# Softmax row sums in a fused attention and expert kernel: GpSimd adds the four diagonal blocks, VectorE inverts the sums in a form turned by 32x32 blocks

## The chip, the cores and the metric

The kernel runs on one core of a Trainium2 chip. The metric is the device time of one launch in microseconds (us). Shown with it are the times of three runs and one profiled execution, whose trace gives every duration below.

## The reference

The input is 4 sequences of 2048 rows of 512 numbers, fp32. Each row is normalised (`xn`). Then come two branches, and their product is added to the input:

```python
x = L0_attn_x
xn = _layernorm(x, axis=-1)
s = _L0_attn_ref(xn, L0_attn_W_qkv, L0_attn_W_out)
g = _silu(_L0_ffn_ref(xn, L0_ffn_router_w, L0_ffn_router_b, L0_ffn_we_gate, L0_ffn_we_up, L0_ffn_we_down))
x = x + s * g
```

`s` is causal attention with 16 heads of 32 columns, rotary positions and softmax over the keys. `g` is a mixture of 8 experts, two of them chosen for each row. The change lies in the attention alone, in the sums by which the softmax divides:

```python
scores = jnp.where(causal[None, None], scores, -jnp.inf)
attn = jax.nn.softmax(scores, axis=-1)
o = jnp.einsum('bhqk,bhkd->bhqd', attn, v)
```

## The kernel before, in words

The program runs five stages one after the other: `project`, `route`, `attend`, `experts` and `combine`. The change is in `attend` (L784) and in the plan that sets its order, `AttentionPlan` (L630).

**Tiling.** `attend` works in 16 iterations, each for one sequence and a quad of 4 heads. The 2048 queries are cut into 4 chunks of 512 (`c` is 0 to 3), the keys into blocks of 128 (`kb`). Attention is causal, so chunk `c` needs the blocks 0 to 4c+3. The first 4c are full: all 512 queries see them. The last four are diagonal blocks, and of these block `d` concerns the last 512, 384, 256 or 128 queries. A pair (chunk, block) is a round; the rounds of an iteration are numbered 0 to 39, and the chunks begin at rounds 0, 4, 12 and 24.

**What a round holds.** TensorE forms the scores of a key block transposed, keys on the partitions, for each of the 4 heads (T, L1071; a diagonal block has a mask matmul, L1069, ahead of it). ScalarE takes the exponential from PSUM into one of 16 buffers `probsT` (L1015), which hold four rounds. One round later TensorE multiplies them with the values, the four heads side by side in four strips of 32 columns of the array, and gathers this in `o_psum` (V, L1081). The other stream, S (L1048), gives the same scores with queries on the partitions, 19 rounds ahead of their use; VectorE takes row maxima of them (L966), and at the end of each chunk's S stream it forms and turns the negative maxima (four small instructions, L973 to L986), which SyncE's queue then stores into the query operand (step W).

**The sums (Z, L1101).** The sum over the keys of each query and head is a matmul of the probabilities with ones into `z_psum`, again with four heads in four strips. Full blocks come in pairs: GpSimd adds the two blocks (step A, L913, 128x512 for each head), and TensorE multiplies the pair's sum. Each of the four diagonal blocks is multiplied by itself, with 512, 384, 256 and 128 columns, one round after its T. So a chunk has 2c groups of pairs and four groups of diagonals; a group is four matmuls, one for each head, and each stands in the trace as two records.

**After a chunk.** ScalarE copies `o_psum` (Co, L1021) and `z_psum` (Cz, L1025) out, in the second round of the next chunk. VectorE inverts the 512 columns of the copied sums in four parts, one in each of four rounds (R, L991). In the sixth round GpSimd multiplies the output with the inverses (O, L920), and SyncE's queue stores it (U).

**What sets the order.** Each engine's program is the plan's list, sorted by (round, slot): T and S of a round alternate in slots 0 to 3.5, V has slot 4, Z slot 5, and `due` (L653) gives each Z group its round. Every engine carries out its part in that order, and semaphores hold it back where data or buffers are missing: T waits for a free one of three `t_psum` banks, S for one of three `s_psum` banks, the exponential for a `probsT` buffer whose V and Z (or pair sum) are done (L1008 to L1012). GpSimd's list also holds step X: in rounds 0, 10, 20 and 30 it loads a tile of 128 rows of `xn` (L925, L926), three rounds on it scatters them to the experts' rows in DRAM (L936, two indirect transfers, and a third of zero rows, L941, for the first tile), and later it waits until they are done.

```python
            due += [(self.base[c] + 2 * m + 1 + 3, 0, ("pair", c, m)) for m in range(2 * c)]
            due += [(self.base[c] + TPC * c + d + 1, 1, ("diag", c, d)) for d in range(TPC)]
```

## Time and profile before

| what | value |
|---|---|
| median of 3 runs | 4672.67 us (4665.74 to 4673.44) |
| the profiled execution: its own time | 4669.02 us |
| its span, first to last instruction | 4667.3 us |
| mean granted TensorE clock | 0.977 of full speed |
| `attend`'s steady part: first to last Z matmul | 782.4 to 3062.9 us |

An execution's time is its span and 1.7 us around it. Busy time is the union of an engine's instructions. Matmuls are pipelined and their ends are modelled, so TensorE's busy share says little; the starts of its instructions, in order of time, say more. "Idle before" is the time in which an engine stood still ahead of an instruction, and the name behind the arrow is the work whose end was the last that the profile knows of.

### The profile page before, as it was taken

What the parts mean: (1) busy time and instruction counts of PE and PEld (TensorE: products, weight loads), DVE (VectorE), ACT (ScalarE), POOL (GpSimd) and SP (SyncE); (2) the same over time, 40 slices, a digit from 0 to 9 for tenths busy, and PEclk for the clock granted to TensorE, in tenths of its full rate; (3) what the DMA queues carried; (4) which work ended last, traced back from release to release, by engine and by line L of the source; (5) the groups of instructions that cost most, each with busy time, mean ns of one, the idle gap of its engine ahead of it and who ended that gap; (6) DMA issues with size and microseconds to landing.
All of it is one profiled execution on the core that took longest, in us unless ns stands there. A gap on an engine that the chain in (4) does not pass through costs nothing. (4 is left out here: it accounts for less than half of the span.)

```text
span 4667.3 us, 94861 instructions
## 1 busy us (share of the span) xinstructions
PE 4459.6 (96%) x28444; PEld 2942.3 (63%) x28444; DVE 3034.0 (65%) x5340; ACT 2416.8 (52%) x4831; POOL 1867.9 (40%) x1752
## 2 busy tenths in 40 slices
PE   7999977999999999999999999979999999999898
PEld 5777753445444454444444444459999999999633
DVE  4555547777776776776777777536666666666465
ACT  2222221555555555555555555556666666666411
POOL 2333342564545654555545556421111111111353
PEclk9999996999999999999999999989999999999899
DMA  4555555224333133432333322147777777777797
GB/s 175 183 184 188 189 174 116 68 70 96 94 94 85 54 89 92 94 87 61 84 94 89 94 72 66 40 165 234 234 236 234 237 235 235 234 236 237 238 333 268
DMA packets 365137, 710.37 MB, mean 152 GB/s; under 512 B 37456, under 2 KB 70352, under 8 KB 358480
## 3 DMA queue, kind: packets, MB, share of 16 engines
q1 hardware_dynamic: 292544, 529.74, 39.4%
q0 software_dynamic: 26880, 88.10, 5.6%
q10 hardware_dynamic: 45456, 89.14, 5.1%
q8 instruction: 157, 2.57, 0.2%
q14 instruction: 100, 0.82, 0.1%
HBM read 495.05 MB, written 210.76 MB: 151 GB/s over the span
## 5 line engine op out<-in xcount | busy, mean ns | idle before, releaser
L966 DVE TENSOR_REDUCE attend_piece_max<-attend_s_psum 128x1 f32<-128x512 f32 (+3 forms) x2560 | 1422.7, 602 | 596.1 <-PE attend_s_psum L1048 579.4
L1015 ACT ACTIVATE attend_probsT<-attend_t_psum 128x512 f32<-128x512 f32 (+3 forms) x2560 | 1269.9, 536 | 1038.0 <-PE attend_t_psum L1071 1001.6
L913 POOL TENSOR_TENSOR attend_prob_pairs<-attend_probsT 128x512 f32<-128x512 f32 x768 | 961.1, 1279 | 531.7 <-ACT attend_probsT L1015 530.9
L1071 PE MATMUL attend_t_psum<-attend_operands_q_rows,attend_operands_k_rows 98*128 98x512 f32 (+3 forms) x2560 | 1054.8, 414 | 11.3 <-issue 7.4
L1048 PE MATMUL attend_s_psum<-attend_operands_k_rows,attend_operands_q_rows 96*128 96x512 f32 (+3 forms) x2560 | 1041.2, 410 | 12.2 <-ACT attend_probsT L1015 10.1
L1194 DVE TENSOR_TENSOR experts_weights_part<-experts_raw,experts_weights_part 128x512 fp32r<-128x512 f32 x876 | 629.8, 751 | 158.9 <-ACT experts_weights_part L1189 141.8
L1071 PEld LDWEIGHTS attend_t_psum<-attend_operands_q_rows,attend_operands_k_rows 98*128 98x128 f32 x2560 | 499.2, 195 | 312.5 <-ACT attend_probsT L1015 183.2
L1216 POOL TENSOR_TENSOR experts_hidden_part<-experts_hidden,experts_hidden_part 128x256 fp32r<-128x256 f32 x288 | 235.4, 817 | 1074.6 <-ACT experts_hidden_part L1258 1074.6
L1081 PE MATMUL attend_o_psum<-attend_probsT,attend_operands_v_blocks 128*32 128x512 f32 (+3 forms) x5120 | 603.5, 543 | 3.3 <-issue 1.7
L1048 PEld LDWEIGHTS attend_s_psum<-attend_operands_k_rows,attend_operands_q_rows 96*128 96x128 f32 x2560 | 511.0, 200 | 73.8 <-DVE attend_piece_max L966 44.5
L1189 ACT ACTIVATE experts_weights_part<-experts_raw 128x512 fp32r<-128x512 f32 x876 | 506.2, 618 | 21.9 <-DMA experts_raw<-in_wg 20.8
L1301 PE MATMUL experts_gate_psum<-experts_xT_part,experts_weights_part 128*128 128x256 f32 x3456 | 467.7, 285 | 1.6 <-DVE experts_xT_part L1205 1.6
L1301 PE MATMUL experts_up_psum<-experts_xT_part,experts_weights_part 128*128 128x256 f32 x3456 | 462.0, 283 | 0.0
L1301 PEld LDWEIGHTS experts_gate_psum<-experts_xT_part,experts_weights_part 128*128 128x128 f32 x3456 | 439.5, 192 | 7.5 <-issue 2.0
L1301 PEld LDWEIGHTS experts_up_psum<-experts_xT_part,experts_weights_part 128*128 128x128 f32 x3456 | 435.8, 192 | 0.0
L1315 PE MATMUL experts_y_psum<-experts_weights_part,experts_hidden_part 128*128 128x512 f32 x1728 | 405.3, 390 | 0.0
L422 PE MATMUL project_qk_half<-project_xT_part,project_w_part 128*128 128x512 f32 x1536 | 375.8, 398 | 0.0
L1315 PEld LDWEIGHTS experts_y_psum<-experts_weights_part,experts_hidden_part 128*128 128x128 f32 x1728 | 319.8, 188 | 63.4
L1232 DVE TENSOR_TENSOR experts_hidden<-experts_up_psum,experts_gate 128x256 f32<-128x256 f32 x288 | 120.0, 417 | 333.3 <-ACT experts_gate L1254 333.3
L422 PEld LDWEIGHTS project_qk_half<-project_xT_part,project_w_part 128*128 128x128 f32 x1536 | 283.8, 188 | 64.6
L1069 PEld LDWEIGHTS attend_t_psum<-attend_operands_maskT,end_operands_identity_bf 128*128 128x128 bf16 x1024 | 99.8, 97 | 292.9 <-issue 174.0
L991 DVE RECIPROCAL attend_z_sum<-attend_z_sum 128x128 f32<-128x128 f32 x256 | 240.3, 941 | 55.8 <-ACT attend_z_sum L1025 55.8
(132 smaller groups left out, 4281.3 us busy)
## 6 DMA issues: line engine op xcount, KB each, us to landing
experts_raw<-in_wg SPq DMA_DIRECT2D x73, 1024.0 KB, 5.2
experts_raw<-in_wu SPq DMA_DIRECT2D x73, 1024.0 KB, 5.2
experts_raw<-in_wd SPq DMA_DIRECT2D x73, 1024.0 KB, 6.2
attend_operands_k_rows<-kT_parts SPq DMA_DIRECT2D x48, 1024.0 KB, 13.0
attend_operands_q_rows<-qT_parts SPq DMA_DIRECT2D x192, 256.0 KB, 4.8
experts_x_rows<-sorted_rows SPq DMA_DIRECT2D x73, 512.0 KB, 7.4
expert_rows<-experts_y_rows ACTq DMA_DIRECT2D x72, 512.0 KB, 7.6
qT_parts<-project_rotated_part SPq DMA_DIRECT2D x128, 256.0 KB
```

Source lines behind the costliest of these rows:

```text
L422: last = nc.tensor.matmul(qkp[2 * (r % 2) + h][:, :], w[w2][:, k, col:col + P], xT[n][a][:, k, :], start=m == 0, stop=m == 3 * KD - 1)
L913: nc.gpsimd.tensor_tensor(pair[:, mine % AR, :], pt[:, a % PR, :], pt[:, b % PR, :], ALU.add)\
L966: nc.vector.tensor_reduce(mx[:, s, h, t, piece:piece + 1], s_ps[i % SU][:, 0:w], AX, ALU.max).then_inc(s_used, 1)
L991: nc.vector.reciprocal(zf[:, n % 2, cols], zf[:, n % 2, cols]).then_inc(inverted, 1)
L1015: nc.scalar.activation(pt[:, i % PR, 0:w], t_ps[i % TR][:, 0:w], ACT.Exp, scale=SCALE)\
L1048: last = nc.tensor.matmul(dst[:, 0:w], qt[c][0:KQ, h, t * P:(t + 1) * P], kt[par][0:KQ, h, piece * CH:piece * CH + w], start=piece < c, st ...
L1071: nc.tensor.matmul(dst[:, 0:CH - off], kt[par][0:KM, k, kb * P:(kb + 1) * P], qt[c][0:KM, k, off:CH], start=not diag, stop=True, skip_grou ...
L1081: last = nc.tensor.matmul(o_ps[h * DH:(h + 1) * DH, off:CH], vt[par][:, kb, h * DH:(h + 1) * DH], pt[:, (n * QUAD + h) % PR, 0:CH - off], ...
L1189: nc.scalar.activation(wp[n][0][:, m, k, :], raw[:, m, k, :], ACT.Copy).then_inc(w_hi, 1)
L1194: nc.vector.tensor_tensor(wp[n][1][:, m, k, :], raw[:, m, k, :], wp[n][0][:, m, k, :].bitcast(f32), ALU.subtract).then_inc(w_lo, 1)
L1301: last = nc.tensor.matmul(dst[:, 0:BLK], wp[n][w2][:, m, k, f * P:(f + 1) * P], xT[n][a][:, k, :], start=s == 0, stop=s == 3 * KD - 1)
L1315: last = nc.tensor.matmul(yps[t][:, :], hp[n][a][:, k, t * P:(t + 1) * P], wp[n][w2][:, 2, k, :], start=k == 0 and s == 0, stop=k == KD - ...
```

## The change

GpSimd adds up the last three diagonal blocks and the last 384 columns of the first one, in three steps for each head: 384, 256 and 128 columns, in place in one buffer of `prob_sums`. TensorE multiplies this sum with ones as one group of 384 columns (`tri`), in the second round of the next chunk; what is left of the first diagonal block, its first 128 columns, is a group of its own (`head`). The pairs stay as they were (`sum`, TOGETHER is 2 for each chunk). The exponential waits for the steps of the sum that read its buffer, and for `head`.

The copy Cz on ScalarE goes. VectorE reads `z_psum` itself, in the third round of the next chunk: a transpose by 32x32 blocks brings the sums, which are alike in the 32 rows of a head, into a form whose column 0 of each block holds 32 sums in 32 partitions. It inverts 128x16 numbers instead of 128x512, and a second transpose, of a broadcast input, turns them back (both in the fourth round). O and U move from the sixth round to the fifth.

```diff
-            due += [(self.base[c] + 2 * m + 1 + 3, 0, ("pair", c, m)) for m in range(2 * c)]
-            due += [(self.base[c] + TPC * c + d + 1, 1, ("diag", c, d)) for d in range(TPC)]
+            base, tri, size = self.base[c], TPC * c, TOGETHER[c]
+            for kb in range(0, tri, size):
+                group = ("sum", c, kb, size)
+                due.append((base + kb + size + 2, 0, group))
+                adds += [(base + kb + step + 2, group, step) for step in range(size - 1)]
+            due += [(base + tri + (1 if c else 2), 1, ("head", c, tri, 1)),
+                    (base + tri + TPC + 1, 2, ("tri", c, tri, TPC))]
+            adds += [(base + tri + step + 2, ("tri", c, tri, TPC), step) for step in range(TPC - 1)]
...
-        for p, (_, c, m) in enumerate(self.pairs):
+        for n, (r, _, _) in enumerate(adds):
             for h in range(QUAD):
-                put(self.base[c] + 2 * m + 2, h + 0.5, "A", p, h)
+                put(r, h + 0.5, "A", n, h)
...
-            put(end + 1, 2.5, "Cz", c)
-            for k, (r, slot) in enumerate(((1, 3.55), (2, 3.55), (3, 3.55), (4, 3.55))):
-                put(end + r, slot, "R", c, k)
-            put(end + 5, 3.7, "O", c)
-            put(end + 5, 3.8, "U", c)
+            for k, r in enumerate((2, 3, 3)):
+                put(end + r, 0.05 if k == 0 else 3.55, "R", c, k)
+            put(end + 4, 3.7, "O", c)
+            put(end + 4, 3.8, "U", c)
...
+                        if step == 0:
+                            before = bank_before(rank, AR // QUAD, len(p.summed))
+                            back = own if before >= 0 else own - 1
+                            reached(pool, z_done, back * NZ + p.groups.index(p.summed[before]) + 1)
                         else:
-                            group = p.groups.index(p.pairs[(before + NA) // QUAD])
-                            reached(pool, z_done, (own - 1) * NZ + group + 1)
-                        nc.gpsimd.tensor_tensor(pair[:, mine % AR, :], pt[:, a % PR, :], pt[:, b % PR, :], ALU.add)\
-                            .then_inc(paired, 1)
+                            earlier = p.adds.index((group, step - 1))
+                            pool.wait_ge(added, own * NA + earlier * QUAD + k + 1)
+                        w = CH if what == "sum" else (TPC - 1 - step) * P
+                        dst = sums_of[:, (rank * QUAD + k) % AR, 0 if what == "sum" else step * P:][:, 0:w]
+                        first = dst if step else pt[:, a % PR, CH - w:CH]
+                        nc.gpsimd.tensor_tensor(dst, first, pt[:, b % PR, 0:w], ALU.add).then_inc(added, 1)
...
-                        dve.wait_ge(z_cp, own * CPB + n + 1)
-                        cols = slice(k * P, (k + 1) * P)
-                        nc.vector.reciprocal(zf[:, n % 2, cols], zf[:, n % 2, cols]).then_inc(inverted, 1)
+                        if k == 0:
+                            dve.wait_ge(z_done, own * NZ + p.groups.index(("tri", n, TPC * n, TPC)) + 1)
+                            nc.vector.transpose(zt[:, :, :].rearrange("p b j -> p (b j)"), z_ps[:, :])\
+                                .then_inc(z_cp, 1)
+                        elif k == 1:
+                            dve.wait_ge(z_cp, own * CPB + n + 1)
+                            nc.vector.reciprocal(zr[:, :], zt[:, :, 0]).then_inc(inverted, 1)
+                        else:
+                            dve.wait_ge(inverted, own * CPB + n + 1)
+
+                            reached(dve, ot_done, own * CPB + n - 1)
+                            nc.vector.transpose(zf[:, n % 2, :].rearrange("p (b j) -> p b j", j=DH),
+                                                zr[:, :].rearrange("p (b o) -> p b o", o=1)
+                                                .to_broadcast([P, CH // DH, DH])).then_inc(z_back, 1)
...
-                        if p.pair_of(r) is None:
-                            reached(act, z_done, back * NZ + p.group_of(r) + 1)
-                        else:
-                            reached(act, paired, back * NA + p.pair_of(r) * QUAD + k + 1)
+                        reached(act, added, back * NA + p.add_of(r) * QUAD + k + 1)
+                        if p.head_of(r) is not None:
+                            reached(act, z_done, back * NZ + p.head_of(r) + 1)
...
-                    elif kind == "Cz":
-                        act.wait_ge(z_done, own * NZ + 1 + max(
-                            g for g, group in enumerate(p.groups) if group[1] == n))
-                        nc.scalar.activation(zf[:, n % 2, :], z_ps[:, :], ACT.Copy).then_inc(z_cp, 1)
...
-                        if what == "pair":
-                            mine = p.pairs.index(p.groups[n]) * QUAD
-                            pe.wait_ge(paired, own * NA + mine + QUAD)
+                        if what != "head":
+                            pe.wait_ge(added, own * NA + (p.add_after(p.groups[n]) + 1) * QUAD)
+                            rank = p.summed.index(p.groups[n])
                         for h in range(QUAD):
-                            if what == "pair":
-                                off, src = 0, pair[:, (mine + h) % AR, :]
+                            if what == "head":
+                                lo, hi, src = 0, P, pt[:, ((p.base[c] + TPC * c) * QUAD + h) % PR, :]
                             else:
-                                off = m * P
-                                src = pt[:, ((p.base[c] + TPC * c + m) * QUAD + h) % PR, :]
-                            last = nc.tensor.matmul(z_ps[h * DH:(h + 1) * DH, off:CH], ones[:, :],
-                                                    src[:, 0:CH - off], start=first, stop=final,
+                                lo, hi, src = (0 if what == "sum" else P), CH, sums_of[:, (rank * QUAD + h) % AR, :]
+                            last = nc.tensor.matmul(z_ps[h * DH:(h + 1) * DH, lo:hi], ones[:, :],
+                                                    src[:, 0:hi - lo], start=first, stop=final,
                                                     skip_group_check=True)
```

`bank_before` is the helper at L779: the group that used the same buffer last.

## Rows read from the trace of the kernel before

**Rows 1.** The page: busy time and share of the span of each engine.

```profile
PE 4459.6 (96%) x28444; PEld 2942.3 (63%) x28444; DVE 3034.0 (65%) x5340; ACT 2416.8 (52%) x4831; POOL 1867.9 (40%) x1752
```

**Rows 2.** Busy time by stretch, one iteration of attend: stretch, length, engines, clock, DMA.

```profile
core 0: us, PE busy (x) PEld busy (x) DVE busy (x) ACT busy (x) POOL busy (x), PEclk, DMA share, GB/s
2498.00:2641.00 143.00, 142.24 (x997) 70.49 (x997) 105.45 (x194) 83.10 (x170) 77.20 (x70) 1.00 0.36 86
```

**Rows 3.** Timeline of TensorE, chunk 0's last rounds: start, length, instruction, idle before.

```profile
1503.59 0.85 PE L1081 MATMUL attend_o_psum<-attend_probsT,attend_operands_v_blocks 128*32 128x384 f32 x8
...
1506.98 0.64 PE L1081 MATMUL attend_o_psum<-attend_probsT,attend_operands_v_blocks 128*32 128x256 f32 x8
1507.43 0.61 PE L1101 MATMUL attend_z_psum<-attend_probsT,attend_operands_ones 128*32 128x256 f32 x8
...
1510.56 0.43 PE L1081 MATMUL attend_o_psum<-attend_probsT,attend_operands_v_blocks 128*32 128x128 f32 x8
...
1512.65 0.39 PE L1071 MATMUL attend_t_psum<-attend_operands_q_rows,attend_operands_k_rows 98*128 98x512 f32 x1
1513.77 0.50 PE L1048 MATMUL attend_s_psum<-attend_operands_k_rows,attend_operands_q_rows 96*128 96x512 f32 x1 [0.72 <-ACT attend_probsT L1015]
1514.20 1.06 PE L1081 MATMUL attend_o_psum<-attend_probsT,attend_operands_v_blocks 128*32 128x512 f32 x8
1515.20 0.50 PE L1071 MATMUL attend_t_psum<-attend_operands_q_rows,attend_operands_k_rows 98*128 98x512 f32 x1
```

**Rows 4.** Timeline of TensorE, a round of chunk 1 with a Z of 512 columns.

```profile
1527.96 1.07 PE L1081 MATMUL attend_o_psum<-attend_probsT,attend_operands_v_blocks 128*32 128x512 f32 x8
1528.84 1.04 PE L1101 MATMUL attend_z_psum<-attend_probsT,attend_operands_ones 128*32 128x512 f32 x8
1529.82 0.23 PE L1069 MATMUL attend_t_psum<-attend_operands_maskT,end_operands_identity_bf 128*128 128x128 bf16 x1
```

**Rows 5.** Groups by shape, two diagonal Z groups: count, busy us, mean ns, idle before.

```profile
L1101 PE MATMUL attend_z_psum<-attend_probsT,attend_operands_ones 128*32 128x512 f32 x512 | 69.4, 615 | 0.0
...
L1101 PE MATMUL attend_z_psum<-attend_probsT,attend_operands_ones 128*32 128x256 f32 x512 | 39.4, 379 | 0.0
```

**Rows 6.** Waits of 14 iterations (925 to 2927 us): total us, times, longest.

```profile
PE attend_s_psum L1048 <- ACT attend_probsT L1015: 10.1, 14, 0.7
```

**Rows 7.** Timeline of VectorE over the end of chunk 0.

```profile
1508.94 2.42 DVE L966 TENSOR_REDUCE attend_piece_max<-attend_s_psum 128x1 f32<-128x512 f32 x4
1511.40 0.20 DVE L973 TENSOR_REDUCE attend_row_max<-attend_piece_max 128x16 f32<-128x48 f32 x1
...
1512.26 0.91 DVE L991 RECIPROCAL attend_z_sum<-attend_z_sum 128x128 f32<-128x128 f32 x1
1513.09 2.42 DVE L966 TENSOR_REDUCE attend_piece_max<-attend_s_psum 128x1 f32<-128x512 f32 x4
```

**Rows 8.** Groups by shape: inversions, the small transpose, the copy of the sums.

```profile
L991 DVE RECIPROCAL attend_z_sum<-attend_z_sum 128x128 f32<-128x128 f32 x256 | 240.3, 941 | 55.8 <-ACT attend_z_sum L1025 55.8
...
L986 DVE STREAM_TRANSPOSE attend_neg_max_turned<-attend_neg_max_parts 128x32 f32<-128x32 f32 x64 | 13.6, 212 | 6.6
...
L1025 ACT ACTIVATE attend_z_sum<-attend_z_psum 128x512 f32<-128x512 f32 x64 | 39.9, 624 | 0.0
```

**Rows 9.** Groups by shape on GpSimd: adds of 512 and 256 columns, a tiny copy, scatters.

```profile
L913 POOL TENSOR_TENSOR attend_prob_pairs<-attend_probsT 128x512 f32<-128x512 f32 x768 | 961.1, 1279 | 531.7 <-ACT attend_probsT L1015 530.9
...
L1216 POOL TENSOR_TENSOR experts_hidden_part<-experts_hidden,experts_hidden_part 128x256 fp32r<-128x256 f32 x288 | 235.4, 817 | 1074.6 <-ACT experts_hidden_part L1258 1074.6
...
L936 POOL DMA_INDIRECT sorted_rows<-attend_xn_tile,attend_row_index x128 | 129.7, 1014 | 149.1 <-DMA attend_xn_tile<-xn_rows 123.6 <-issue 24.9 <-PE attend_z_psum L1101 0.3
...
L926 POOL COPY attend_row_index<-kept_pos 128x2 int32 x56 | 11.2, 200 | 0.0
```

**Rows 10.** Timeline of GpSimd over the same stretch as rows 7 and after it.

```profile
1513.43 1.27 POOL L920 TENSOR_TENSOR attend_attn_out<-attend_o_sum,attend_z_sum 128x512 f32<-128x512 f32 x1 [28.55 <-ACT attend_o_sum L1021]
1514.66 10.00 POOL L913 TENSOR_TENSOR attend_prob_pairs<-attend_probsT 128x512 f32<-128x512 f32 x8
```

More of the change, by code:

```diff
@@ L650, in __init__ @@
         NR = self.NR
[L653 removed]
+        due, adds = [], []
         for c in range(CPB):
[L655 to L656 removed]
+            base, tri, size = self.base[c], TPC * c, TOGETHER[c]
[6 more added lines that the diff above has]
+            adds += [(base + tri + step + 2, ("tri", c, tri, TPC), step) for step in range(TPC - 1)]
         due.sort(key=lambda g: (g[0], g[1]))
@@ L659, in __init__ @@
         self.NZ = len(self.groups)
-        self.pairs = [g for g in self.groups if g[0] == "pair"]
-        self.NA = len(self.pairs) * QUAD
+        adds.sort(key=lambda g: g[0])
+        self.adds = [g[1:] for g in adds]
+        self.NA = len(self.adds) * QUAD
+        self.summed = [g for g in self.groups if g[0] != "head"]
         at = {}
@@ L704, in part, with add_of, head_of, add_after @@
         return [item for item in self.body if item[1] in kept]
-    def group_of(self, r):
+    def add_of(self, r):
         c, kb = self.rounds[r]
-        full = kb < TPC * c
-        return self.groups.index(("pair", c, kb // 2) if full else ("diag", c, kb - TPC * c))
-    def pair_of(self, r):
+        group = next(g for g in self.summed if g[1] == c and g[2] <= kb < g[2] + g[3])
+        return self.adds.index((group, max(0, kb - group[2] - 1)))
+    def head_of(self, r):
         c, kb = self.rounds[r]
-        return self.pairs.index(("pair", c, kb // 2)) if kb < TPC * c else None
+        return self.groups.index(("head", c, kb, 1)) if kb == TPC * c else None
+    def add_after(self, group):
+        return max(n for n, (g, _) in enumerate(self.adds) if g == group)
 class AttentionOperands:
@@ L806, in attend @@
         pt = sb("probsT", [P, PR, CH], f32)
-        pair = sb("prob_pairs", [P, AR, CH], f32)
+        sums_of = sb("prob_sums", [P, AR, CH], f32)
         of = sb("o_sum", [P, 2, CH], f32)
-        zf = sb("z_sum", [P, 2, CH], f32)
+        zt = sb("z_turned", [P, CH // DH, DH], f32)
+        zr = sb("z_inverse_turned", [P, CH // DH], f32)
+        zf = sb("z_inverse", [P, 2, CH], f32)
         ot = sb("attn_out", [P, 2, CH], f32)
@@ L899, in run @@
                     if kind == "A":
-                        _, c, m = p.pairs[n]
-                        r = p.base[c] + 2 * m
+                        group, step = p.adds[n]
+                        what, c, kb, _ = group
+                        r = p.base[c] + kb + step
                         a, b = r * QUAD + k, (r + 1) * QUAD + k
-                        mine = n * QUAD + k
+                        rank = p.summed.index(group)
                         pool.wait_ge(t_used, own * NTB + b + 1)
-                        before = mine - AR
-                        if before >= 0:
-                            group = p.groups.index(p.pairs[before // QUAD])
-                            pool.wait_ge(z_done, own * NZ + group + 1)
-                        else:
-                            group = p.groups.index(p.pairs[(before + NA) // QUAD])
-                            reached(pool, z_done, (own - 1) * NZ + group + 1)
-                        nc.gpsimd.tensor_tensor(pair[:, mine % AR, :], pt[:, a % PR, :], pt[:, b % PR, :], ALU.add)\
-                            .then_inc(paired, 1)
+                        if step == 0:
+                            before = bank_before(rank, AR // QUAD, len(p.summed))
+                            back = own if before >= 0 else own - 1
+                            reached(pool, z_done, back * NZ + p.groups.index(p.summed[before]) + 1)
+                        else:
+                            earlier = p.adds.index((group, step - 1))
[4 more added lines that the diff above has]
+                        nc.gpsimd.tensor_tensor(dst, first, pt[:, b % PR, 0:w], ALU.add).then_inc(added, 1)
                     elif kind == "O":
                         pool.wait_ge(o_cp, own * CPB + n + 1)
-                        pool.wait_ge(inverted, (own * CPB + n + 1) * 4)
+                        pool.wait_ge(z_back, own * CPB + n + 1)
                         reached(pool, ot_out[n % 2], (own * 2 + n // 2) * 16)
@@ L1086, in run @@
                     elif kind == "Z":
-                        what, c, m = p.groups[n]
+                        what, c, _, _ = p.groups[n]
                         first = n == 0 or p.groups[n - 1][1] != c
```

7 lines of the change are left out of this document (4 added, 3 removed).

## The prediction, written before the change was run

> **What bounds the kernel now.** I began with the busy times of the page [rows 1]: TensorE is busy for 96% of the span, VectorE for 65%, ScalarE for 52%, GpSimd for 40%. A busy TensorE need not be the limit, since the ends of its instructions are modelled, so I went on to the busy times of one iteration of attend [rows 2]: in 143 us VectorE works 105, ScalarE 83, GpSimd 77, at full clock. Nothing but TensorE can set the iteration as a whole; the other engines can do so only in single rounds. The timeline of TensorE then shows what its time is made of. In a round without a Z group the next T starts 1.00 us after V (the V at 1514.20 [rows 3]). In a round with a Z of 512 columns, Z starts 0.88 us after V, and T 0.98 us after that [rows 4]. So the stretch behind the last group is the same, and the Z group costs its whole 0.88 us: nothing hides it. Z matmuls are on the path.
>
> One stall stands out. In the last round of chunk 0 the fourth S starts 0.72 us after TensorE had ended (the row of 1513.77 [rows 3]), and the waits have it once in every iteration (14 times in 14 iterations, 10.1 us [rows 6]). They put it down to ScalarE, but VectorE's timeline explains it better [rows 7]: the row-maximum instructions and one inversion stand between two bursts of reductions, the next burst starts at 1513.09, its first reduction ends 0.6 us later (2.42 for four), at 1513.7, and that frees the bank which the S at 1513.77 needs.
>
> **The change, part by part.** *TensorE.* Per chunk the diagonal groups had 512, 384, 256 and 128 columns; now there is one of 384 (the sum) and one of 128 (the head). These two are moved; what goes is one group of 512 and one of 256. By the spacing from V to Z they cost 0.88 us [rows 4] and 0.45 us (1506.98 to 1507.43 [rows 3]): 1.33 us. With 4 chunks and 16 iterations that is 64 x 1.33 = 85 us. The other way to cost it, the union of their busy time, gives 69.4 + 39.4 = 109 us [rows 5]; that counts tails which the next instructions overlap, so I take 85 and keep 109 as an end.
>
> *VectorE.* Four inversions of 941 ns go [rows 8], 3.8 us per chunk. Two transposes of 512 columns and an inversion of 16 columns come. The trace has no such transpose. Its nearest row is the 32-column one, 212 ns [rows 8]. The low end is the pace of the reductions, 0.60 us for 512 columns [rows 7]; the high end is 16 times the small one, 3.4 us. I take the small one and 480 more columns at the reductions' pace, 0.21 + 0.57 = 0.78 us, because most of a 32-column instruction is a fixed part (a reduction of 16x48 numbers to 16 takes 0.20 [rows 7]). The short inversion lies between an eighth of 941 ns and the whole, 0.12 to 0.94 us; I take 0.3. Sum 1.9 us, so VectorE saves about 1.9 us per chunk. That is off the path except at the stall: without the inversion the burst at 1513.09 starts some 0.8 us earlier. TensorE arrives earlier too there (the 128-column group in that round is gone), so of the 0.72 us I count 0.5 as gained, between 0 and 0.72: 16 x 0.5 = 8 us.
>
> *A new wait on VectorE.* The first transpose stands at the head of the third round of the next chunk and waits for the sum's matmuls, the last work of TensorE's second round. Queued behind it are that round's four reductions, and for those TensorE's S waits. T and S together take about 0.47 us of TensorE, so the fourth S, which needs the first bank again, comes 1.65 us into the burst. A transpose of t us lets the first reduction end at about t + 0.7: no stall up to t of 0.95. I price it at nothing, and the cover is the third bank.
>
> *ScalarE.* The copy of 0.62 us goes [rows 8]. ScalarE has 60 us of idle time in an iteration [rows 2]; nothing. Its exponentials now wait for adds instead of Z groups; these are due a round or more ahead of the buffer's reuse, so nothing again.
>
> *GpSimd.* Twelve adds per chunk come, four of 384, 256 and 128 columns each. The trace has 1279 ns for 512 columns, 817 ns for 256 in another stage, and 200 ns for an instruction with almost no data [rows 9]. On a line from 200 to 1279 they take 1.01, 0.74 and 0.47 us; the ends are pure proportion (0.96, 0.64, 0.32) and no saving at all (1.25 each, as eight in a row take 10.00 us [rows 10]). Four of each, back to back: 3.9 + 2.85 + 1.75 = 8.5 us per chunk, 34 us per iteration: GpSimd goes from 77 to 111 us of some 137. Off the path if the sum is ready when TensorE wants it. The tightest place is chunk 0, where the scatters (two or three of 1.01 us, with gaps up to 3.9 us [rows 9]) stand in the middle of the second step: 12.4 us for the chain. TensorE's starts of V [rows 3] (1503.59, 1506.98, 1510.56, 1514.20) span 10.6 us, after the change about 9.0 (less a 384 group made 128, a 256, a 128 and the stall); with the round ahead, in which step one can begin, and the V in front of the sum, 3.3 + 9.0 + 0.9 = 13.2 us. So some 0.8 us are left there, and more in the other chunks. Behind the adds in GpSimd's list stand the scatters, the product O and the next pair's adds; the pair has two more rounds before its Z.
>
> *Moved steps.* O and the store U come one round earlier. On GpSimd O passes nothing. On SyncE's queue the store of chunk 3 (round 4 of the next iteration) now stands ahead of chunk 2's eight stores of row maxima (W, round 5), and can hold them back until O is done, some 2 us; these rows are needed in round 12, over 20 us later, so nothing. The first Z of a chunk waits for VectorE's transpose in place of ScalarE's copy; in chunk 0 (the head, end of the third round) about a V and a burst lie between, in other chunks more.
>
> **The sum.** 85 + 8 = 93 us, against the profiled execution's own time of 4669.0 us (1.7 us over its span): 4576 us. The median of the three runs shown is 3.7 us above that execution, 0.08%, and the three lie within 0.17%; a measurement of this kernel can tell about 0.2% from no change. I give 4576.
>
> **The rivals.**
>
> *VectorE pays the transposes (the other side).* If a transpose of 512 columns costs like 16 small ones, 3.4 us, TensorE stalls by t - 0.95 = 2.45 us at the first, and as much at the second, a round later: 64 x 4.9 = 314 us, 4890 us. It eats the whole gain from t = 1.68 us on (2 x 64 x 0.73 = 93). Against it: the 32-column row lies only some 10 ns above a 48-number reduction. Chance 0.05.
>
> *VectorE's pace becomes the floor of the narrow rounds.* The rounds with a V of 256 or 128 columns get shorter. From V to V the last one took 3.64 us [rows 3]; less the stall and the 128 group (half of 0.45) that leaves 2.7, while four reductions need 2.42 us, and the row maxima 0.9 more at some ends of streams. If the floor is reached, a chunk loses about 0.45 us of the gain (29 us) and the stall stays (8 us): 4613 us. For it: both numbers are near each other; against it: three banks and the longer rounds around them. Chance 0.12.
>
> *The sum comes late in chunk 0.* If the chain takes 2 us more than the 0.8 us of room, TensorE stands at the sum's matmuls in every iteration: 16 x 2 = 32 us, 4608 us. Were a narrow add as slow as a wide one, every chunk would be late; the 817 ns for 256 columns speak against that. Chance 0.07.
>
> *GpSimd's adds and VectorE's row maxima shut each other out.* In the end of chunk 0 GpSimd stood idle for 28.55 us before 1513.43 [rows 10], so the row maxima of 1511.40 to 1512.26 met no add. After the change the second and third step run there, and a VectorE instruction that waited for one running add of up to 1.01 us would put this onto the stall: 16 x 0.6 = 10 us, up to 16 us, 4586 to 4592 us. The Trainium skill (SBUF — State Buffer, section SBUF: two separate sides) has such a rule: a GpSimd instruction and a VectorE one with two SBUF inputs or in a two-port mode take a shared pair of ports as an exclusive lock, and the later one waits for the whole of the earlier. One of the row-maximum instructions has two SBUF inputs (L981); by that rule it would be 4586 or more, and no row shown here bears it out or refutes it. Chance 0.12.
>
> **How the numbers follow.** My forecast has the rest, 0.64, with a range of its own from 4549 (109 + 11 us gained) to 4592. The 80% range goes from 4553 to 4615: it takes in the lock, the floor and the late sum, leaves out the transpose rival and the last bit of the low end. Faster by over 0.2%: all but the first rival and a rest of 0.01, 0.94; no change 0.01; slower 0.05.
>
> **What would show it right or wrong.** Right: Z records of 128, 384 and 512 columns alone, 64 x 4 matmuls fewer at 512 and at 256; the iteration falls from 143 to about 137 us, with TensorE still at over 97% of it; the wait of S once per iteration is 0.2 us or gone; the new transposes take 0.6 to 1.0 us; GpSimd's busy time in an iteration is 105 to 115 us; TensorE waits for adds at the sum for under 1 us per iteration. The prediction is wrong if TensorE idles ahead of the sum's matmuls or of S in the third and fourth rounds of a chunk, if the transposes exceed 1.7 us, or if rounds with a narrow V don't shrink.

## The result, and the profile after

| what | before | after |
|---|---|---|
| median of 7 runs | 4672.67 us (4663.79 to 4675.61) | 4686.36 us (4683.53 to 4692.84) |
| profiled execution, its span | 4669.02, 4667.3 us | 4686.36, 4684.7 us |
| mean granted TensorE clock | 0.977 | 0.967 |

The ratio is 1.0046, with a 95% interval of 1.0037 to 1.0056; the two medians alone give 1.0029. So the change made the kernel slower by 0.3 to 0.5%, where 2% faster was forecast. The page's busy times answer to [rows 1]:

```profile
PE 4396.5 (94%) x27420; PEld 2916.6 (62%) x27420; DVE 3010.8 (64%) x5276; ACT 2385.7 (51%) x4767; POOL 2400.9 (51%) x2520
```

TensorE is busy for 63 us less and has 1024 records fewer, and still the program takes longer; so the question is where TensorE waits. The busy times of two iterations (columns as in [rows 2]), the first one and one that starts later:

```profile
782.30:919.50 137.20, 136.74 (x923) 68.14 (x922) 96.75 (x185) 80.02 (x165) 107.86 (x116) 0.99 0.23 61
925.00:1070.00 145.00, 138.62 (x933) 68.78 (x933) 104.09 (x190) 80.77 (x166) 110.94 (x119) 0.98 0.33 84
```

The first iteration takes the 137 us that were forecast. The others take some 145, and TensorE stands still for 6.4 us of them. The waits of 14 iterations, in the columns of [rows 6]:

```profile
PE attend_s_psum L1077 <- DVE attend_piece_max L989: 88.4, 21, 6.3
...
ACT attend_probsT L1048 <- POOL attend_prob_sums L937: 29.1, 25, 1.3
...
PEld attend_z_psum L1129 <- POOL attend_prob_sums L937: 13.6, 55, 0.3
```

The stall of S, 0.72 us before, has become 6.3 us. The adds are not late: the sum's matmuls wait for them for 13.6 us in 14 iterations, 0.3 us at most. ScalarE's exponentials wait for them for 29.1 us, and for as long (29.6 us) in the first experiment below, which is fast. VectorE over the end of chunk 0, the stretch of [rows 7]:

```profile
1507.54 0.71 DVE L1023 STREAM_TRANSPOSE attend_z_inverse<-attend_z_inverse_turned 128x512 f32<-128x512 f32 x1
1508.18 2.45 DVE L989 TENSOR_REDUCE attend_piece_max<-attend_s_psum 128x1 f32<-128x512 f32 x4
1510.66 0.20 DVE L996 TENSOR_REDUCE attend_row_max<-attend_piece_max 128x16 f32<-128x48 f32 x1
1510.90 5.76 DVE L1002 TENSOR_SCALAR attend_neg_max_parts<-attend_row_max 128x16 fp32r<-128x16 f32 x1
1516.69 0.18 DVE L1004 SCALAR_TENSOR_TENSOR attend_neg_max_parts<-attend_row_max,attend_neg_max_parts 128x16 fp32r<-128x16 f32 x1
...
1517.11 2.46 DVE L989 TENSOR_REDUCE attend_piece_max<-attend_s_psum 128x1 f32<-128x512 f32 x4
```

GpSimd in the same stretch, to be laid beside [rows 10]:

```profile
1506.73 3.77 POOL L937 TENSOR_TENSOR attend_prob_sums<-attend_prob_sums,attend_probsT 128x256 f32<-128x256 f32 x7
1510.47 1.28 POOL L943 TENSOR_TENSOR attend_attn_out<-attend_o_sum,attend_z_inverse 128x512 f32<-128x512 f32 x1
1511.71 4.91 POOL L937 TENSOR_TENSOR attend_prob_sums<-attend_probsT 128x512 f32<-128x512 f32 x4
```

And TensorE, as in [rows 3], where the V at 1518.56 is the one of 1514.20:

```profile
1509.33 0.42 PE L1110 MATMUL attend_o_psum<-attend_probsT,attend_operands_v_blocks 128*32 128x128 f32 x8
...
1517.83 0.80 PE L1077 MATMUL attend_s_psum<-attend_operands_k_rows,attend_operands_q_rows 96*128 96x512 f32 x1 [6.23 <-DVE attend_piece_max L989]
1518.56 1.94 PE L1110 MATMUL attend_o_psum<-attend_probsT,attend_operands_v_blocks 128*32 128x512 f32 x8
1520.27 1.51 PE L1129 MATMUL attend_z_psum<-attend_prob_sums,attend_operands_ones 128*32 128x384 f32 x8
```

Read the three together. The negation of chunk 2's row maxima (L1002), 128x16 numbers, takes 5.76 us. It is issued at 1510.90, while GpSimd's product O runs, and ends at 1516.66; the last of the four adds behind O ends at 1516.62. GpSimd has no gap in between. The reductions queue behind the negation, S waits for them, and from V to V this round takes 9.23 us (3.64 before). Over the whole run, that line by duration (min/median/max) shows how rare such a case is:

```profile
L1002 DVE TENSOR_SCALAR attend_neg_max_parts<-attend_row_max x64: 174/175/5780, 740.6 to 3026.7; 128x16 fp32r<-128x16 f32 x64
```

It is long 15 times, once in each iteration but the first, where no O of an earlier iteration precedes the adds. A second loss follows, in the busy times by stretch:

```profile
1506.00:1511.00 5.00, 5.00 (x35) 2.76 (x35) 4.81 (x11) 3.32 (x7) 4.97 (x9) 1.00 0.99 211
1511.60:1517.80 6.20, 0.00 (x0) 0.00 (x0) 6.06 (x5) 1.18 (x3) 5.02 (x5) 0.78 1.06 313
1517.80:1519.00 1.20, 1.17 (x5) 0.49 (x9) 1.20 (x3) 0.00 (x0) 0.00 (x0) 0.50 1.24 296
1519.00:1521.60 2.60, 2.60 (x16) 0.40 (x8) 0.57 (x1) 0.00 (x0) 0.00 (x0) 0.50 1.07 187
1521.60:1524.00 2.40, 2.40 (x16) 1.66 (x16) 2.15 (x4) 1.68 (x4) 0.00 (x0) 0.94 0.77 199
```

The granted clock falls from full (2.4 GHz) while TensorE idles and is 0.50, the 1.2 GHz level, up to about 1521.6 after work has resumed: V takes 1.94 us instead of 1.06. The next round, into which the change moves the sum's matmuls, takes 5.3 us here (1518.56 to 1523.86) and 6.3 in every second iteration, 5.8 on the mean; in the first experiment below, where S ahead of it stalls for 0.7 us at most, it takes 3.7. Together the two rounds cost 145.0 - 137.1 = 7.9 us (137.1 is an iteration of that experiment) in 15 iterations, 118 us; 4686 - 118 = 4568.

Why was there a gap before? O waited for the fourth inversion, which stood on VectorE behind these very row maxima: inversion at 1512.26 [rows 7], O at 1513.43 after 28.55 us of idle time [rows 10]. The turned inversion is due one round sooner and is done at 1508.25 (the second transpose, L1023 above) instead of 1513.17, so O now waits for nothing and fills the space between the sum's last step and the pair's adds.

### The profile page after: what moved, and what is told of

It reads as the page before. It is cut to its first block and busy times, and to the rows that moved or that the text cites. A ratio compares the mean times of both kernels' runs of the same rounds, so it can differ in the third digit from the quotient of the medians.

```text
span 4684.7 us, 95249 instructions
## 1 busy us (share of the span) xinstructions
PE 4396.5 (94%) x27420; PEld 2916.6 (62%) x27420; DVE 3010.8 (64%) x5276; ACT 2385.7 (51%) x4767; POOL 2400.9 (51%) x2520
## 5 line engine op out<-in xcount | busy, mean ns | idle before, releaser
L937 POOL TENSOR_TENSOR attend_prob_sums<-attend_probsT 128x512 f32<-128x512 f32 (+1 forms) x1024 | 1210.1, 1209 | 542.1 <-ACT attend_probsT L1048 541.1
L1110 PE MATMUL attend_o_psum<-attend_probsT,attend_operands_v_blocks 128*32 128x512 f32 (+3 forms) x5120 | 614.7, 553 | 3.2 <-ACT attend_o_sum L1054 3.0
L937 POOL TENSOR_TENSOR attend_prob_sums<-attend_prob_sums,attend_probsT 128x256 f32<-128x256 f32 (+1 forms) x512 | 287.4, 593 | 8.5 <-ACT attend_probsT L1048 6.4
L312 POOL TENSOR_TENSOR project_rotated<-project_rope_products 128x512 f32<-128x512 f32 x64 | 82.8, 1294 | 369.4 <-DVE project_rope_products L288 282.5
```

The costliest lines, as they stand in the source:

```text
L937: nc.gpsimd.tensor_tensor(dst, first, pt[:, b % PR, 0:w], ALU.add).then_inc(added, 1)
L1110: last = nc.tensor.matmul(o_ps[h * DH:(h + 1) * DH, off:CH], vt[par][:, kb, h * DH:(h + 1) * DH], pt[:, (n * QUAD + h) % PR, 0:CH - off], ...
```

## The experiments

The theory: while GpSimd works without a gap, certain VectorE instructions are kept out until its run ends. Rivals: the negation is slow for a reason of its own (its data, its wait); only one instruction form is affected; the new adds or the turned inversion alone are what costs.

**A gap ahead of O.** O of chunk 3 waits until the next iteration's row maxima of chunk 2 are negated.

```diff
                         pool.wait_ge(z_back, own * CPB + n + 1)
+                        if n == CPB - 1 and not (isinstance(own, int) and own == NIT - 1):
+                            pool.wait_ge(m_hi, (own + 1) * CPB + 3)
```

> The changed kernel, in which GpSimd waits for VectorE's negation (L1002) of the row maxima of chunk 2 before it begins the product O of chunk 3; nothing is left out. Theory (the negation is shut out for as long as GpSimd works without a gap): the negation takes 0.2 us in all 64 cases, the fourth S behind it stalls for 0.5 us or less, an iteration takes 137 to 138 us in place of 145, and the time is 4686 - 15 x 7.7 = about 4570 us. Rival (the 5.8 us come from something else at that place, such as the transfers that SyncE's queue has in flight there): the negation still takes 5.7 us and the time stays within 10 us of 4686. Rival (the sum of the diagonal blocks is late, GpSimd being short of time): holding GpSimd back by 0.5 to 1 us makes it later still, 4690 to 4705 us.

Measured: 4572.42 us (4568.16 to 4578.65), ratio 0.9807 (0.9788 to 0.9826). One added wait turns the loss into the forecast gain. The negation by duration, and an iteration:

```profile
L1004 DVE TENSOR_SCALAR attend_neg_max_parts<-attend_row_max x64: 174/174/176, 740.7 to 2908.0; 128x16 fp32r<-128x16 f32 x64
```

```profile
1605.30:1742.40 137.10, 136.29 (x929) 68.14 (x928) 97.89 (x189) 80.37 (x165) 110.67 (x119) 1.00 0.35 88
```

**The gap one instruction later, and three later.** The same wait stands ahead of chunk 1's first add, or of its third.

```diff
+                        if (what, c, kb, k) == ("sum", 1, 0, 0):      # third add: (..., 2)
+                            pool.wait_ge(m_hi, own * CPB + 3)
```

> The same wait, placed behind O: GpSimd waits before the first add of chunk 1's first pair, so the negation meets O alone. Theory: it ends when O ends, so it takes 0.85 us (1511.74 - 1510.90 of the changed kernel's trace) in place of 5.76; the stall of S is about 1.3 us, the clock stays full, and the time is some 15 x 1 us over that of the wait ahead of O, about 4585 us. If one GpSimd instruction alone could shut it out, and not a run of them, the changed kernel would already have shown 0.85 us. Rival (something else): 5.7 us and 4686.

> The same wait, placed between the second and the third of the four adds of that pair. Theory: the negation takes what is left of O and two adds, 0.85 + 2 x 1.22 = 3.3 us, so the stall is some 3.8 us and the time about 4570 + 15 x 3.8 = 4625 us, up to 4640 if the clock falls in the stall. Rival (something else): 5.7 us and 4686.

One execution of each: 4587.3 and 4646.92 us. The negation's line, of the first and of the second:

```profile
L1004 DVE TENSOR_SCALAR attend_neg_max_parts<-attend_row_max x64: 174/174/902, 743.0 to 2930.9; 128x16 fp32r<-128x16 f32 x64
```

```profile
L1004 DVE TENSOR_SCALAR attend_neg_max_parts<-attend_row_max x64: 174/174/3327, 739.2 to 2986.2; 128x16 fp32r<-128x16 f32 x64
```

The negation ends where the gap is put: 0.90, 3.33 and, with no gap, 5.78 us. So at this place it waits for GpSimd's run and not for one instruction of it: with no gap it lets four ends of an instruction pass. With the gap after O, S loses at most 1.4 us; with the later one 3.8 us, and the clock drops again (0.52 in the stretch behind), which together took 7 us more than the upper end of what I expected.

**The negation as a reduction.** One SBUF input, no elementwise form; the difference behind it (two SBUF inputs) stays.

```diff
-                        nc.vector.tensor_scalar(high, top, -1.0, None, ALU.mult).then_inc(m_hi, 1)
+                        nc.vector.tensor_reduce(high, mx[:, s, :, :, 0:c + 1], AX, ALU.max, negate=True).then_inc(m_hi, 1)
```

> The changed kernel with the negation done by a reduction (a maximum with the sign changed) in place of the tensor-scalar instruction; GpSimd is as in the changed kernel. The next instruction of the chain (L1004) reads two tensors from SBUF. Theory one (only the mode in which the tensor-scalar form reads and writes through two ports is shut out): no instruction of the chain takes over 0.25 us, 4570 us. Theory two (two inputs from SBUF are shut out as well, as the Trainium skill has it): the reduction takes 0.2 us, and L1004 now takes about 5.5 us; the time stays near 4686.

4679.44 us (4668.19 to 4685.94), ratio 1.0029 (1.0017 to 1.0040). The wait only moves on to the next instruction:

```profile
L1002 DVE TENSOR_REDUCE attend_neg_max_parts<-attend_piece_max x64: 179/196/221, 740.3 to 3016.9; 128x16 fp32r<-128x16 f32 x16, 128x16 fp32r<-128x32 f32 x16, 128x16 fp32r<-128x48 f32 x16, 128x16 fp32r<-128x64 f32 x16
...
L1004 DVE SCALAR_TENSOR_TENSOR attend_neg_max_parts<-attend_row_max,attend_neg_max_parts x64: 174/175/5527, 740.5 to 3017.1; 128x16 fp32r<-128x16 f32 x64
```

Two forms are kept out, then, and a reduction is not. The Trainium skill (SBUF — State Buffer, section SBUF: two separate sides) names just these, a VectorE instruction in a two-port mode and one with two SBUF inputs; here they took 5.76 and 5.53 us (in which mode the negation ran, no trace shows). It has the lock last for one instruction. The runs so far differ: the later one got in only where GpSimd paused, and that decides. Two runs below show that it can also get in earlier.

**The whole chain by reductions.** The difference too becomes reductions with one SBUF input (`mtwo` holds the negated maximum, which the reduction ahead now writes, and minus its rounded part).

```diff
-                        nc.vector.tensor_scalar(high, top, -1.0, None, ALU.mult).then_inc(m_hi, 1)
+                        nc.vector.tensor_reduce(high, mtwo[:, s, :, :, 0:1], AX, ALU.max).then_inc(m_hi, 1)
...
-                        nc.vector.scalar_tensor_tensor(out=low, in0=top, scalar=-1.0, in1=high.bitcast(f32),
-                                                       op0=ALU.mult, op1=ALU.subtract).then_inc(m_lo, 1)
+                        nc.vector.tensor_reduce(mtwo[:, s, :, :, 1], high.bitcast(f32)
+                                                .rearrange("p h (t o) -> p h t o", o=1), AX, ALU.max, negate=True)\
+                            .then_inc(m_back, 1)
...
+                            nc.vector.tensor_reduce(low, mtwo[:, s, :, :, :], AX, ALU.add).then_inc(m_lo, 1)
```

> The changed kernel with the whole row-maximum chain made of reductions that read one tensor from SBUF each (negated maximum, rounded part, its sign turned, sum of the two); GpSimd is as in the changed kernel. Theory (two-port forms and two SBUF inputs are shut out by a running GpSimd instruction, one SBUF input is not): every instruction of the chain takes 0.25 us or less while O and the adds run beside it, S stalls for 0.9 us or less, and the time is within 8 us of that of the gap ahead of O, 4565 to 4580. Rival (VectorE can't get in at all while GpSimd works at full tilt, or this place is slow for another reason): one of them takes over 5 us, 4675 or more.

4578.11 us (4571.56 to 4586.41), ratio 0.9800 (0.9783 to 0.9816), though GpSimd runs on without a gap. GpSimd over the end of chunk 0, and the last of the reductions, by duration (the one of this stretch starts at 1486.67):

```profile
1485.85 1.28 POOL L945 TENSOR_TENSOR attend_attn_out<-attend_o_sum,attend_z_inverse 128x512 f32<-128x512 f32 x1
1487.09 4.99 POOL L939 TENSOR_TENSOR attend_prob_sums<-attend_probsT 128x512 f32<-128x512 f32 x4
```

```profile
L1010 DVE TENSOR_REDUCE attend_neg_max_parts<-d_neg_max_and_minus_high x64: 185/185/189, 745.5 to 2922.6; 128x16 fp32r<-128x32 f32 x64
```

No data, schedule or wait of GpSimd's was changed here, only the form of VectorE's small instructions (three that became four reductions); this and the gap settle the cause from both sides: GpSimd's work, and the two forms that can't pass beside it.

**The adds alone; the turned inversion alone.** In the first the copy Cz and four inversions of 128 columns are back, a round later; in a second form one inversion to a round. In the other the four diagonal groups are back.

```diff
-            for k, r in enumerate((2, 3, 3)):
-                put(end + r, 0.05 if k == 0 else 3.55, "R", c, k)
+            put(end + 2, 2.5, "Cz", c)
+            for k, (r, slot) in enumerate(((2, 3.55), (3, 3.55), (4, 3.55), (4, 3.56))):   # spread: 2, 3, 4, 5
+                put(end + r, slot, "R", c, k)
```

> One part of the change alone: GpSimd adds the diagonal blocks and TensorE multiplies their sum, but ScalarE copies the sums and VectorE inverts them in four parts of 128 columns, as before, a round later than before. Theory: TensorE saves its 85 us; the product O of chunk 3 has to wait for the fourth inversion, which stands behind the row maxima of chunk 2 on VectorE, so GpSimd has a gap there and the negation passes in 0.2 us; 4585 to 4600 us. Rival (twelve more adds per chunk are what makes the changed kernel slow): 4670 or more.

> The adds alone once more, with the four inversions in four rounds (in the run before two of them stood in one round behind the row maxima, and S waited 2.3 us for VectorE there) and the product O a round later. Theory: the negation passes in 0.2 us, S waits 0.7 to 1 us per iteration for VectorE, TensorE's 85 us show: 4580 to 4600 us, if ScalarE's stall of 4 us at the end of its loop (12 times in the run before, where the trace shows ScalarE with no instruction at all) doesn't come back. If that stall belongs to the form of ScalarE's program and not to chance, it stays: 50 to 75 us more, 4640 to 4670. Rival (the adds make it slow): a wait of TensorE or ScalarE for adds of over 1 us per iteration.

> The other part alone: the diagonal blocks are multiplied one by one as before, and VectorE inverts the sums in the turned form, a round earlier than in the changed kernel as the sums are ready earlier. Theory: the product O ends before the row maxima of chunk 2, the first pair's adds can't start before its exponentials, so the negation finds GpSimd idle and takes 0.2 us; TensorE's work is as before and only the stall of 0.7 us per iteration goes: 4655 to 4665 us. Rival (the turned form itself brings the wait): the negation takes 5 us, and the time is near 4668 + 15 x 8 = 4790 us.

Adds alone: 4689.71 us, ratio 1.0050 (1.0031 to 1.0068); spread: 4710.49 us, ratio 1.0100 (1.0084 to 1.0116). Both miss by far. The negation is free in the first (176 ns at most), but not in the spread form (31 of 64 take 2.0 to 2.3 us), and another cost came in with both; ScalarE's timeline at the turn of an iteration:

```profile
2076.54 0.28 ACT L1035 ACTIVATE attend_probsT<-attend_t_psum 128x128 f32<-128x128 f32 x1 [0.20 <-PE attend_t_psum L1092]
2080.64 2.11 ACT L1035 ACTIVATE attend_probsT<-attend_t_psum 128x512 f32<-128x512 f32 x4 [3.82 <-issue]
```

ScalarE stands 3.8 us there and waits for nothing that the profile shows, and the instruction queue has 115 packets (102 after the change). I took the longer instruction list for the cause and shortened it, with two of ScalarE's waits once a round instead of once a head:

```diff
-                        reached(act, v_done, back * NR + r + 1)
+                        if k == 0:
+                            reached(act, v_done, back * NR + r + 1)
```

> The adds alone for the third time: as the last run of it, but ScalarE waits for V and for the head once a round and not once a head, so its list is shorter (559 profiled ScalarE instructions per iteration before, where the kernel before has 539 and the changed kernel 547). Theory one (the loop's list is too long for what ScalarE holds of it, so its end is fetched anew in each iteration): the stall of 4 us of ScalarE at the end of its loop goes, fewer instruction-queue packets are moved (115 in the run before, 102 in the changed kernel), and the time is 4580 to 4605 us. Theory two (the stall comes from where the waits stand, not from the length): it stays, 4690 to 4715 us.

4639.42 us (4634.19 to 4642.13), ratio 0.9942 (0.9925 to 0.9959): 102 packets and no such stall, as expected, but the time misses by 34 us, and in this order of work the negations of chunks 1 and 3 meet adds (31 of 64 are long, 29 of them take 2.0 to 2.3 us, the longest 6.6); how much of the miss that makes was not tested.

The kernels with the spread inversions also bound what was read above. Chunk 3's negation and the instruction with two SBUF inputs behind it are issued inside a run of seven adds without a gap, and both get in before it ends at 1139.62; VectorE, then GpSimd, in the shorter of the two:

```profile
1133.77 2.06 DVE L1000 TENSOR_SCALAR attend_neg_max_parts<-attend_row_max 128x16 fp32r<-128x16 f32 x1
1135.86 0.92 DVE L1002 SCALAR_TENSOR_TENSOR attend_neg_max_parts<-attend_row_max,attend_neg_max_parts 128x16 fp32r<-128x16 f32 x1
```

```profile
1132.05 7.57 POOL L935 TENSOR_TENSOR attend_prob_sums<-attend_probsT 128x512 f32<-128x512 f32 x7
```

The negation waits for the add that runs and for one more, the next instruction for one. This came in 16 and in 14 of the 16 iterations of these two kernels. So the wait can be any part of the run from one instruction up to the whole; why VectorE gets in between two adds here and not behind O stays open.

To test the length of ScalarE's list by itself, ScalarE repeats a wait in the fastest kernel below:

> The kernel with one chain a round later (4561 us), in which ScalarE repeats the wait ahead of each copy of the output five times more: 20 more instructions in the loop's list, 567 in place of 547, and no more work. If the length of ScalarE's list is what cost the kernels with 559 instructions their 3.8 us per iteration: ScalarE stands idle for about 3.8 us once in every iteration from the second on, with nothing named that it waits for, the instruction queue shows about 115 packets in place of 102, and since ScalarE has some slack the time is 4590 to 4625 us. If the stall in those kernels came from the copy of the sums or the later inversions instead: 102 packets, no such stall, and 4558 to 4568 us.

4568.97 us (4566.15 to 4576.69), ratio 0.9796 (0.9777 to 0.9814), 115 packets, and one stall of 2.4 us without a named cause in 14 iterations, where the kernel with the spread inversions has 14 of up to 4.1. The packets follow the length, the stall does not; my explanation of it falls, and what holds ScalarE in the two kernels (the first and the spread form) stays open. The adds by themselves were thus never seen clean of other costs.

The turned inversion alone: 4676.57 us (4665.85 to 4683.91), ratio 1.0015 (1.0004 to 1.0026). It was expected to take the 0.72 us stall away and gain 4 to 14 us. The stall of S only moves:

```profile
PE attend_s_psum L1058 <- DVE attend_piece_max L968: 15.0, 28, 0.6
```

Twice 0.6 us for once 0.7 [rows 6]: no gain. No negation is kept out here (229 ns at most).

**Row maxima a round later.** On top of the reductions, every chunk's chain moves back a round (step M); then only chunk 2's.

```diff
+            put(done, 3.57, "M", c)        # then: put(done if c == 2 else done - 1, 3.57, "M", c)
```

> The chain of reductions that read one SBUF tensor each, moved one round later, behind the next round's four reductions, where VectorE waits for the sum's matmuls anyway. Theory: what is left of the stall of S (0.7 us in an iteration with the gap ahead of O) goes as well; an iteration takes about 136.3 us and the time is 4560 to 4566 us. If the stall merely moves to the third round of the chunk, behind VectorE's first transpose, it stays at 4570 to 4578.

> The chain of single-input reductions, with only chunk 2's chain a round later; the others keep their place (in the run before, chunk 3's stores of row maxima came too late for its first T, 19.3 us in 13 waits). Theory: the last round of chunk 0 takes 2.5 us as in that run, nothing waits for the stores, an iteration takes 136.5 to 136.8 us, and the time is 4558 to 4568 us. If the stores of chunk 2 are late too, or the clock falls, 4570 or more.

All chains: 4616.64 us, ratio 0.9882 (0.9865 to 0.9899), a miss: S no longer waits, but T does, for the stored row maxima.

```profile
PE attend_t_psum L1106 <- DMA attend_operands_q_rows<-attend_neg_max_turned: 21.7, 14, 2.7
```

Chunk 2's alone: 4561.37 us (4559.16 to 4569.00), ratio 0.9778 (0.9765 to 0.9792). It beats both kernels, with an iteration of 136.7 us, and the stall left over is

```profile
PE attend_s_psum L1083 <- DVE attend_piece_max L992: 5.1, 14, 0.4
```

## Why the prediction was wrong, by its own steps

**TensorE's 85 us: near.** With the gap ahead of O, an iteration takes 137.1 us, and the kernel 4572.42 us, where 4576 was forecast. The 143 us of [rows 2] are a stretch laid around one iteration; from V to V, the medians of the 40 rounds over 14 iterations add up to 142.3 us before and 137.1 with the gap. 16 x 5.2 = 83 us, as the spacing said; the union of busy time (109) was too high.

**The stall's 8 us: wrong.** With the gap ahead of O, S still waits as long as in [rows 6] (9.7 us in 15 waits), and the turned inversion alone gained nothing. That the total came near 4576 all the same, once the wait on GpSimd was out of the way, is luck: something went that the prediction did not see. In the kernel before, TensorE stands still at the turn of every second iteration and waits for nothing that the profile shows (waits of 14 iterations, columns of [rows 6]):

```profile
PE attend_t_psum L1071 <- issue: 7.4, 6, 1.5
```

In the stretch behind one of these stalls (1494.10 to 1499.00) the clock is 0.52. By the spacing of V, the 15 turns lose 19.6 us before and 3.4 with the gap ahead of O, so some 16 us of the gain lie there. The turned inversion alone keeps these stalls (8.4 us in 6 waits). Why the changed kernel and the one with the gap don't have them, no run shows.

**Transposes, inversion, adds: right.** The groups by shape and the durations by line, in place of the estimates of 0.78, 0.3, and 1.01, 0.74, 0.47 us:

```profile
L1014 DVE STREAM_TRANSPOSE attend_z_turned<-attend_z_psum x64: 716/717/718, 797.1 to 3085.2; 128x512 f32<-128x512 f32 x64
...
L1018 DVE RECIPROCAL attend_z_inverse_turned<-attend_z_turned x64: 242/244/253, 803.2 to 3085.9; 128x16 f32<-128x16 f32 x64
...
L1023 DVE STREAM_TRANSPOSE attend_z_inverse<-attend_z_inverse_turned x64: 711/712/714, 803.5 to 3086.2; 128x512 f32<-128x512 f32 x64
```

```profile
L937 POOL TENSOR_TENSOR attend_prob_sums<-attend_probsT 128x384 f32<-128x384 f32 x256 | 250.0, 1005 | 175.8 <-ACT attend_probsT L1048 175.5
...
L937 POOL TENSOR_TENSOR attend_prob_sums<-attend_prob_sums,attend_probsT 128x256 f32<-128x256 f32 x256 | 180.5, 735 | 5.7 <-ACT attend_probsT L1048 3.7 <-POOL attend_prob_sums L937 0.3
...
L937 POOL TENSOR_TENSOR attend_prob_sums<-attend_prob_sums,attend_probsT 128x128 f32<-128x128 f32 x256 | 108.9, 450 | 2.8 <-ACT attend_probsT L1048 2.7
```

GpSimd's 111 us per iteration came out at 110.9, and the sum is in time in chunk 0. So three of the rivals (dear transposes, VectorE's pace, a late sum) did not come.

**The step that failed: "shut each other out".** The sum has no term for VectorE waiting on GpSimd; it stands among the rivals alone. TensorE idled ahead of S in the last round of chunk 0, which was one of the prediction's own signs of being wrong. The rival had the place (the row maxima at the end of chunk 0) and the mechanism right, and both its size and its chance wrong. I priced it at one running add of at most 1.01 us, 16 x 0.6 to 16 us, with a chance of 0.12. Here the whole run of GpSimd had to end, O and four adds, 5.6 us more than the 174 ns, and TensorE's slow level adds some 2 us: 118 us in place of 10 to 16. I also looked only at the instruction with two SBUF inputs; the one that stopped first was the negation ahead of it, with one.

The chance could have been read from the same trace, in the stage `project`, where a VectorE instruction with two SBUF inputs runs 64 times: 32 times no GpSimd instruction runs beside it, and it takes 0.68 us; 32 times one does, and it takes 0.93 to 1.37. All of them by duration, then one case on VectorE and on GpSimd:

```profile
L266 DVE TENSOR_TENSOR project_rotated_part<-project_rotated,project_rotated_part x64: 680/806/1371, 63.6 to 682.4; 128x512 fp32r<-128x512 f32 x64
```

```profile
322.32 1.34 DVE L266 TENSOR_TENSOR project_rotated_part<-project_rotated,project_rotated_part 128x512 fp32r<-128x512 f32 x1 [3.76 <-ACT project_rotated_part L340]
```

```profile
321.85 1.27 POOL L319 TENSOR_TENSOR project_rotated_part<-project_rotated,project_rotated_part 128x512 fp32r<-128x512 f32 x1 [0.52 <-ACT project_rotated_part L340]
```

That bears the rival out for one GpSimd instruction; that the wait can go on through a run of them, nothing in this trace showed.

**And the sentence that hid it: "On GpSimd O passes nothing".** True of the order, and not the question. O's new readiness closed the only gap in which VectorE's small instructions had stood; [rows 10] showed the 28.55 us of idle time, and eight adds in 10.00 us behind it, so the length of the run to come could have been read there.

## What to carry to other kernels

When work moves to GpSimd or becomes ready earlier there, list the VectorE instructions of the two forms that waited here (a tensor-scalar one from SBUF to SBUF, and one with two SBUF inputs), and ask for each how long GpSimd will then run without a gap: up to that whole run, and not one instruction, is what such an instruction can lose. Cheap ways out are to write them as reductions with a single SBUF input, or to give GpSimd a wait at a place where it has slack. And a stall of TensorE can be dearer than its length: after the 6.2 us here the clock stayed at the lower level for a while, which cost some 2 us more.

## What the runs showed of the hardware that was not expected

- A 128x16 VectorE instruction issued inside a gapless run of GpSimd waited to its end: 5.76 us through five instructions, 3.33 us through three, 0.90 us through one. In two other kernels such an instruction got in after one or two adds while the run went on.
- In `attend` only the two forms did. Of 64 transposes of 512 columns from SBUF, 63 started while a GpSimd instruction ran, and none took over 714 ns; the inversion of 16 columns likewise (253 ns at most).
- After an idle time of 6.2 us TensorE worked at the 1.2 GHz level for another 3.8 us in the iteration shown, and after one of 3.8 us the clock also fell (0.52 in the stretch after it).
- Still open: what stops ScalarE for 3.8 us at the turn of an iteration in two of the kernels, and TensorE for up to 1.5 us at every second turn in the kernel before. Whether GpSimd's scatters keep VectorE out as its adds do was not tried.
